# Delta-rule layer with a feed-forward on eight cores: the last two weight loads behind the keys' loads

### What is the reference?

```python
xn = layernorm(x)
# attention on xn (normed again, with affine): a gated delta rule with two states S, R for each head
q, k, v = h @ Wq.T, h @ Wk.T, h @ Wv.T
alpha, aR = sigmoid(h @ Wa.T + ba), sigmoid(h @ WaR.T + baR)
beta, gamma = sigmoid(h @ Wb.T + bb), sigmoid(h @ Wg.T + bg)
for t in range(T):
    kn = k_t / norm(k_t)
    r = clip(v_t - S^T kn, -1, 1)
    S = a_t * S;  S += b_t * kn (v_t - kn S)
    R = aR_t * R; R += g_t * kn (r - kn R)
    o_t = S^T q_t + R^T q_t
attn = o @ Wo.T + xn
# feed-forward on xn
g = silu(xn @ w1.T * s1) * (xn @ w2.T * s2)
g = gelu(g @ h1.T * sh1)
g = gelu(g @ h2.T * sh2)
ffn = g @ w3.T * s3
out = x + attn + ffn
```

### What was edited?

The call of `load_ffn_rest`, which issues the loads of `hw2` and `w3`, moves within SyncE's body of k = 2: from behind N's blocks of quad 4 to the end, behind the keys' loads of quad 3. The sizes, the semaphores and every other engine's program stay.

```diff
                 lanes_out(k + 1)
                 blocks_out(k + 2, 0)
                 blocks_out(k + 2, 1)
-                if k == 2:
-                    load_ffn_rest()
                 if k == 4:
                     load_wo(4)
                 keys_out(k + 2)
                 lanes_in(k + 2)
                 if k == 1:
                     load_weights(3)
                 if k == 2:
                     load_wo(2)
                 keys_in(k + 1)
+                if k == 2:
+                    load_ffn_rest()
```

### What did one profiled run look like?

The page is one execution under the profiler, slowest core; times in us unless marked ns, Lnnn a source line. Parts: engine busy times, 40 slices in busy tenths (PEclk is TensorE's granted clock), DMA queues, the critical chain, the costliest instruction groups (busy, mean ns, idle before and its releaser), DMA issues.

```text
span 324.2 us, 14361 instructions; the slowest of 8 cores (314.0 to 324.2 us)
## 1 busy us (share of the span) xinstructions
PE 291.3 (90%) x6184; PEld 236.0 (73%) x6184; DVE 236.8 (73%) x535; ACT 136.0 (42%) x279; POOL 150.5 (46%) x279
## 2 busy tenths in 40 slices
PE   0898899778997999999996994999999999999995
PEld 0663575456886888888985984889766987799884
DVE  4379997996579979897995694679783774554554
ACT  4397891686249364436535243264534010010100
POOL 9346042066827585937650778483667004500000
PEclk9999999985599999999999798799999999999999
DMA  6920026043022411460439014402343322030001
GB/s 133 293 90 1 1 77 157 10 81 98 3 53 34 115 37 35 90 190 5 74 46 283 13 34 67 131 4 54 61 136 99 70 34 85 20 66 4 4 2 34
DMA packets 46270, 22.92 MB, mean 71 GB/s; under 512 B 36224, under 2 KB 43264, under 8 KB 46208
## 3 DMA queue, kind: packets, MB, share of 16 engines
q1 hardware_dynamic: 46208, 22.01, 27.6%
HBM read 13.94 MB, written 8.06 MB: 68 GB/s over the span
## 4 chain that ended last, share of the span: by engine, by line
PE 50%; DMA 15%; POOL 10%; DVE 9%; SPq 7%; issue 5%; ACT 3%; ACTq 0%; DVEq 0%; POOLq 0%
PE bank L594 6%; DMA lane_n<-n_dram 6%; POOL lane_x L287 5%; PE bank L491 5%; POOL lane_t L284 5%; SPq L337 4%; DMA n_dram<-AR 4%; PE bank L612 4%; DMA x_dram<-lane_x 3%; PE bank L624 3%; PE bank L710 2%; PE bank L636 2%; PE bank L675 2%; PE bank L648 2%; PE bank L774 2%
## 5 line engine op out<-in xcount | busy, mean ns | idle before, releaser
L284 POOL TENSOR_TENSOR lane_t<-lane_n,lane_x 128x15 f32<-128x15 f32 (+7 forms) x105 | 32.8, 312 | 52.0 <-DMA lane_n<-n_dram 44.2
L594 PE MATMUL bank<-kq,Kt 64*64 64x64 f32 (+1 forms) x1024 | 45.9, 237 | 3.2 <-DVE AS L1270 1.9
L594 PEld LDWEIGHTS bank<-kq,Kt 64*64 64x64 f32 x1024 | 40.2, 138 | 8.2 <-issue 8.0
L287 POOL TENSOR_TENSOR lane_x<-lane_x,lane_t 128x15 f32<-128x15 f32 (+7 forms) x105 | 35.9, 342 | 8.2
L1846 ACT ACTIVATE kend<-Kt,ek 128x64 f32<-128x64 f32 x96 | 23.7, 338 | 4.1 <-DVE Kt L1236 4.1
L1782 ACT ACTIVATE ea<-bank,cols 128x256 f32<-128x256 f32 x32 | 13.4, 469 | 28.7 <-PE bank L547 17.4
L259 POOL TENSOR_TENSOR dk<-cum 128x512 f32<-128x512 f32 x7 | 8.9, 1265 | 35.6 <-DVE cum L1209 35.4
L1651 POOL TENSOR_TENSOR KQF<-efull,kn 128x768 f32<-128x768 f32 x8 | 16.8, 2104 | 13.6 <-ACT efull L1820 12.9
L1864 ACT ACTIVATE oS<-bank 128x512 f32<-128x512 f32 x8 | 4.8, 597 | 41.2 <-PE bank L762 41.2
L1270 DVE COPY_PREDICATED AS<-cst,bank 128x384 f32<-128x384 int32 x32 | 18.5, 580 | 4.3 <-PE bank L594 3.9
L710 PE MATMUL bank<-yS,AS 64*64 64x64 f32 x256 | 17.1, 226 | 3.2 <-issue 2.2
(11 more groups left out here) (159 smaller groups left out, 797.8 us busy)
## 6 DMA issues: line engine op xcount, KB each, us to landing
k_dram<-kend SPq DMA_DIRECT2D x8, 384.0 KB, 3.1
kend_in<-k_dram SPq DMA_DIRECT2D x32, 96.0 KB, 3.1
wt<-in_win SPq DMA_DIRECT2D x4, 640.0 KB, 6.5
XF<-x_dram SPq DMA_DIRECT2D x32, 64.0 KB, 2.4
lane_n<-n_dram SPq DMA_DIRECT2D x16, 124.0 KB, 3.3
x_dram<-lane_x SPq DMA_DIRECT2D x16, 124.0 KB, 2.6
hw<-in_h1T SPq DMA_DIRECT2D x1, 1024.0 KB, 9.7
n_dram<-AS SPq DMA_DIRECT2D x32, 32.0 KB, 2.0
```

What stands on the lines that cost most here:

```text
L284: eng.tensor_tensor(tv, lane_n[n % 2][:, m * SUB + m + 1:m * SUB + BASE].unsqueeze(2).to_broadcast([L, rows, m + 1]), xv[:, m, 0:m + 1].un ...
L287: eng.tensor_tensor(xv[:, m + 1:, 0:m + 1], xv[:, m + 1:, 0:m + 1], tv, ALU.subtract).then_inc(s["lane_step"], 1)
L594: ins = pe.matmul(v3(dst[hd[h], o:o + kinds * C], kinds)[:, :, i * SUB:(i + 1) * SUB], Kt[n % 2][hd[h], m * 96 + i * SUB:m * 96 + i * SUB ...
```

### How fast was the old version?

| | |
|---|---|
| time, median of 3 (lowest to highest) | 325.99 us (321.75 to 328.1) |
| profiled execution | 326.12 us |
| its span, slowest core (core 2) | 324.2 us |
| spans of the eight cores | 314.0 to 324.2 us |
| TensorE busy, of the span | 291.3 us, 90% |
| VectorE | 236.8 us, 73% |
| ScalarE | 136.0 us, 42% |
| GpSimd | 150.5 us, 46% |
| chain that ended last | PE 50%, DMA 15%, POOL 10%, DVE 9%, SyncE 7%, issue 5% |

### Did it help?

The kernel now needs 1.2% less time.

The changed kernel takes 320.88 us (median of 20 executions, 317.64 to 336.76), the kernel before 324.0 us over 20 executions of its own (321.75 to 334.2). The ratio is 0.9884, with a 95% interval of 0.9856 to 0.9912: some 1.2%, or 3.8 us, faster (the two medians differ by 3.1 us). Ratios here compare fast executions alone, as in slow ones four cores show a lower granted clock or the time lies over 1.5% above the kernel's fastest. The profiled execution of the changed kernel took 323.0 us; its cores span 309.5 to 321.1 us, and core 3 is the slowest. The instructions of all engines but SyncE are the same and in the same order.

A forecast was written before the change was run, and what follows sets the result against it. The prediction took core 2, the slowest, as bound by the round trip of quad 4's small inverses. Of up to 4.1 + 3.3 = 7.4 us there, about 5.5 us would come off the median: 320.5 us, range 314.5 to 326.

The forecast's parts named there:

- The lanes' path: Core 2, quad 4: weights behind the keys' loads shorten the two transfers by 7.15 us, covering TensorE's 4.14 us wait for XF.
- the sum: Core 2: two transfers 7.15 us shorter in all; 4.1 us of idle time plus 3.3 us of clock, up to 7.4 us.
- The clock: Core 2, behind the wait for XF: granted clock 0.57 over 8 us; full clock would take some 3.3 us less.
- The stop moves with the weights and stays: TensorE's unexplained stop, 4.06 us on core 1, 2.21 on core 2, moves if the transfer causes it; core 2's may grow 2 us.
- The other cores gain little: Cores other than core 2, at up to 321.9 us of span, keep that stop as their main loss and gain little.
- The gain off the time: Whole kernel: about 5.5 us off the median, less than core 2's gain of up to 7.4 us.
- the other cores become the slowest: With core 2 gaining up to 7.4 us, the others, at up to 321.9 us of span, become the slowest.

### Why was the prediction right, and which of its steps missed?

The forecast of 320.5 us met the measured 320.88 us, and its main mechanism held. Three sizes inside it did not, and the number was met in part by luck.

**The lanes' path: right.** The prediction said that 1.25 MB of weights, issued between the last diagonal blocks (N's) and their load back, one block a lane, hold up both, so that GpSimd starts late and TensorE waits 4.14 us for the inverses (XF), and that the wait goes when the weights stand behind. On core 2 GpSimd's wait for the lanes fell from 12.0 to 2.3 us (the sum had 7.15 us less on that path) and TensorE's wait to nothing.

The weights' place ahead of the lanes' load is the main cause of the measured gain. Over the eight cores that load took 7.4 to 9.5 us from issue to landing, and takes 3.0 to 5.6 us now. The inverses landed 35.5 to 41.2 us after the start of the second output projection, and land after 30.5 to 32.2 us now. In a kernel without the two loads, TensorE is ready for them after 31.9 to 32.3 us. So in the kernel before they were late for a TensorE without stops on every core, by 3 us or more, though only two cores show a wait. On core 2 the last block was held up too (5.49 us); on the other seven it landed in 1.7 to 2.2 us, so there the lanes' load alone was held up. The time that SyncE takes to issue the weights is a small part: on those seven it put the lanes' load off by some 0.5 us.

Runs agree. With no weights at all and the lanes' load issued 8 to 9 us later by hand, all eight cores waited 3.4 to 8.9 us, and the kernel took 1.011 times the time before (325.73 us). With the weights at either of two other places, the kernel took 0.989 times it, as the change does: 320.76 us with them ahead of the blocks (interval to 1.0003) and 319.14 us right behind the lanes' load. What counts is that the weights don't stand between the blocks and the lanes' load; behind the keys is one of several good places. But in both of those runs TensorE's other stops were smaller too, so they don't tell the lanes' share from that of the stops.

**The clock: right.** The 8 us behind core 2's wait for the inverses had a granted clock of 0.57; behind the same matmuls it is 1.00 now. The stop in the middle of a group of matmuls (L624), with no wait in the program, had the same price: on core 1 of the kernel before, the granted clock was 0.54 and 0.61 in the 8 us behind its stop of 4.06 us, and is 1.00 in the changed kernel behind the stop of 1.51 us that is left. The windows of core 1 (stretch, length, busy of PE, PEld, DVE, ACT and POOL, granted clock, DMA share, GB/s), first before, then changed:

```profile
176.00:180.00 4.00, 3.97 (x48) 3.02 (x48) 1.42 (x2) 0.00 (x0) 1.47 (x7) 0.54 0.57 134
180.00:184.00 4.00, 4.00 (x84) 3.06 (x82) 1.94 (x3) 1.11 (x3) 3.37 (x9) 0.61 0.00 0
```

```profile
176.00:180.00 4.00, 3.74 (x76) 2.94 (x76) 1.92 (x6) 0.00 (x0) 1.66 (x7) 1.00 0.18 42
180.00:184.00 4.00, 4.00 (x133) 4.00 (x134) 3.97 (x8) 2.01 (x3) 1.72 (x2) 1.00 0.35 63
```

The second pair does 209 matmuls where the first does 132, at a somewhat later place of the program.

**"The stop moves with the weights and stays": half wrong.** TensorE stops there for its own instructions. Its stops lie 126 matmuls apart, the length of one instruction packet, and each ends 1.2 to 1.8 us after the end of a packet. The stop moved, from the 21st packet to the 23rd, and without the loads six cores have none over 0.7 us and the other two only their wait for the inverses. But it shrank from 2.6 to 4.1 us to 1.3 to 2.5 us, and on six of the eight cores the clock no longer falls behind it. On core 2, where the prediction let it grow by some 2 us, two stops of 0.92 and 2.21 us became one of 1.79 us.

**"The other cores gain little": wrong.** From the second to the fourth output projection the six cores without a wait for the inverses took 59.6 to 61.7 us before and 56.1 to 58.4 us after. On them the two losses hid one another: a TensorE that has stopped for its instructions reaches the inverses late and finds them there. They landed only 0.0 to 3.3 us before these six came to them. So, by these rows and not by a run of its own, a shorter stop alone would have saved them at most that much, and earlier lanes alone nothing; the move did both. The prediction also counted core 0, at 321.9 us, among the cores with the stop as their main loss, but it waited 4.98 us for the inverses and stopped for 1.11 us. Core 2, for which the sum gave 7.4 us, took 10.8 us less in that stretch (67.2 against 56.4). Its rows give nearly that: its stops and its wait came to 7.27 us before and 1.79 us after, and 10.2 us at a granted clock of 0.50, gone now, cost an estimated 5.1 us.

**The gain off the time: too large, and the base too.** It was put at 5.5 us off a median of three executions, 325.99 us; over 20 executions the kernel before takes 324.0 us. So the base was 2.0 us too high and the gain, 3.1 us between the medians, was put 2.4 us too large. That the two nearly cancel is luck.

The measured gain is some 3.8 us by the ratio, though the median core gained 5.0 us where the change acts. Why is not shown: the 5.0 us come from one profiled execution of each kernel, and that of the kernel before took 326.12 us, 2.1 us above its median. A wider spread of the cores is not the reason. In the executions that the ratios are taken from, the slowest core's span lies a median of 3.8 and 4.1 us above the median core's in two sets of the kernel before (12 executions each) and 4.2 us in the changed kernel (12). Nor was core 2 the slowest as a rule: it was in 5 of those 24 executions before. The forecast took one execution's slowest core for the kernel's, while the change gained on every core.

In the profiled execution after the change the slowest core is core 3, which starts its second output projection at 164.8 us where core 1 is there at 155.4 us: 9.4 of the 11.6 us between their spans. PE's timeline of core 3 shows two of its losses there, a wait for an earlier quad's inverses and a stop inside a group:

```profile
136.18 1.47 PE L612 MATMUL bank<-XF,AS 64*64 64x32 f32 x32 [1.98 <-DMA XF<-x_dram]
147.29 0.91 PE L624 MATMUL bank<-Zf,Xc 64*48 64x32 f32 x31 [1.50 <-issue]
```

So "the other cores become the slowest" came true in that execution, by losses ahead of the place of the change, and not for the reason given.

**What stays open.** How the old loss divides between the lanes and the instruction packets in the time of the slowest core. Late lanes were made without weights: on the two cores where they landed as late as in the kernel before (12.4 and 12.6 us after the issue of the last block), the stretch took 62.5 and 62.2 us, all of the old 61.4 us of the median core. Packets as late as in the kernel before, with the lanes clear, were not made; 512 KB more behind the keys gave 0.992 and stops of at most 2.8 us.

### What carries over to other kernels?

A bulk load that nobody needs soon belongs behind the small transfers of a round trip, not ahead of them in the same queue: here 1.25 MB ahead of the load of N's blocks, one a lane, cost 1.2% of the whole time (ratio 0.9884). Moving them gave most of what leaving them out gave (0.9862, with a wide interval). When TensorE idles in the middle of a group without waits while the DMA engines are full, look at the instruction packets: whether the stops lie a packet's length apart in the program (here 126 matmuls), and whether each ends just behind a packet. Where every core shows one loss, look whether another lies hidden behind it before writing off the cores that don't show the first. And count how often the core of the profile is the slowest one (here 5 times in 24) before a forecast rests on it.

### What did the runs show of the hardware that was not expected?

- TensorE's instructions show in the DMA trace as packets of 16.3 KB, each for some 252 matmuls and weight loads, 3.9 to 4.7 us apart in this stretch on a core without the weights. With 1.25 MB of weights and the round trips in flight they came up to 10.4 us apart, and TensorE stood still for up to 4.06 us, until 1.4 to 1.5 us after the packet's end.
- The Trainium skill, page "DMA: Bandwidth & Descriptors", section "Queues, rings and completion order", lets each DMA engine turn from queue to queue at every packet. By that alone an instruction packet should pass soon; here, on six cores, it came 5.0 to 6.3 us after TensorE had begun on the instructions of the packet ahead, against 0.8 to 1.6 us without the weights. The measurement decides; where the packet waited is not in the trace.
- Core 1's stop of 4.06 us was followed by 6.8 us at a granted clock of 0.50, the lower level of 1.2 GHz; stops of 1.32 to 1.86 us on six cores of the changed kernel were followed by 1.00, the level of 2.4 GHz. The length alone does not tell: with the weights ahead of the blocks, a stop of 2.67 us was followed by 1.00, and with them right behind the lanes' load one of 1.66 us by a mean of 0.79 over 8 us.
